# Transformer block in float32, first batch rearranged: moments by aggregate operations, input transposed by token halves, work moved between VectorE and GpSimd

## What was changed

Batch 0's moments (and batch 1's) come from `bn_aggr` and one addition of eps in place of six small operations. The transposed batch 0 lies in four banks, two for each half of the tokens, and ScalarE and VectorE split it in four 128x256 pieces instead of two of 128x512. TensorE's warm-up is 17 matmuls in place of 22. The split of `e32` (first batch) goes from VectorE to GpSimd, ahead of the rest of W2; VectorE reads the values before it quantises W2, and normalises tiles 2 and 3 of batch 1, which GpSimd did.

```diff
@@ -25,14 +25,14 @@
 FILLS, BANKS = 32, 8
 AT_NONE = (30, 31)
 ORDER = (2, 3, 0, 1, 4, 5)
-AT_X0, AT_X1 = 2, 30
+AT_X0, AT_X1 = ((2, 3), (4, 6)), 30
 
 S_COLS = [T - j * P for j in range(TT)]
 S_AT = [sum(S_COLS[:j]) for j in range(TT)]
 
 COL_B1, COL_B2, COL_F1 = 0, 6, 10
 ROW_B2V, ROW_F2, ROW_LNW, ROW_LNB = range(4)
-WARM_UP = 22
+WARM_UP = 17
 
 
 def gated_block(nc, x, x_t, x_norm_rows, w_qkv, w1t, w2t, cols, rows, out):
@@ -142,6 +142,7 @@
             sem("x_stats_made"), sem("x_var_made"), sem("x_rstd_made"), sem("xn_made"))
         x0_stats_made, x0_var_made, x0_rstd_made = (
             [sem(f"{n}{h}") for h in range(2)] for n in ("x0_stats_made", "x0_var_made", "x0_rstd_made"))
+        x1_stats_made = sem("x1_stats_made")
         b2q_beside, wq_hi_made, wq_split, wv_hi_made, wv_split, bias_read, xn1_made = (
             sem("b2q_beside"), sem("wq_hi_made"), sem("wq_split"), sem("wv_hi_made"), sem("wv_split"),
             sem("bias_read"), sem("xn1_made"))
@@ -234,7 +235,7 @@
                 sp.dma_start(out[b, t * P:(t + tiles) * P].rearrange("(t p) c -> p t c", p=P),
                              x_all[:, b, t:t + tiles]).then_inc(stored, 16)
 
-            sp.wait_ge(xT_summed, 2 * CK)
+            sp.wait_ge(xT_summed, 3 * CK)
             with sp.Fori(1, B - 1) as i:
                 spread_x_norm(i + 1)
                 store(i - 1, 0, 2, 2 * i - 1)
@@ -323,18 +324,20 @@
             def batch(i, first=False, second_last=False, last=False):
                 if first:
                     pool.wait_ge(x_rstd_made, 1)
-                    pool.wait_ge(xT_summed, CK)
+                    pool.wait_ge(xT_summed, 2 * CK)
                     pool.wait_ge(w1_quantized, 1)
                     xn1_tile(0)
                     xn1_tile(1)
                     pool.wait_ge(v_shift_made, CK + 1)
                     nc.gpsimd.tensor_scalar(row[:, ROW_B2V], row[:, ROW_B2V], v_shift[:, CK:CK + 1], None,
                                             ALU.add).then_inc(v_centred, 1)
+                    pool.wait_ge(e_made, 1)
+                    nc.gpsimd.tensor_copy(e["hi"][:], e32[:]).then_inc(e_hi_made, 1)
+                    pool.wait_ge(e_hi_made, 1)
+                    nc.gpsimd.tensor_tensor(e["lo"][:], e32[:], e["hi"][:].bitcast(FP32),
+                                            ALU.subtract).then_inc(e_split, 1)
                     pool.wait_ge(w2_quantized, 1)
-                    pool.wait_ge(e_split, 1)
                     quantise_rest()
-                    xn1_tile(2)
-                    xn1_tile(3)
                 elif not last:
                     pool.wait_ge(xT_loaded, 16 * i)
                     pool.wait_ge(x_norm_loaded, 16 * i)
@@ -413,9 +416,11 @@
                     nc.scalar.copy(xT["hi"][:, k], xT32[:, k]).then_inc(xT_hi_made, 1)
 
             weight_hi(1, 1)
-            for k in range(CK):
-                act.wait_ge(xT_summed, k + 1)
-                nc.scalar.copy(xT["hi"][:, k], bank[AT_X0 + k][:]).then_inc(xT_hi_made, 1)
+            for h in range(2):
+                half = slice(2 * h * P, 2 * (h + 1) * P)
+                for k in range(CK):
+                    act.wait_ge(xT_summed, 2 * h + k + 1)
+                    nc.scalar.copy(xT["hi"][:, k, half], bank[AT_X0[h][k]][:, half]).then_inc(xT_hi_made, 1)
 
             def fold_hi(n):
                 act.wait_ge(folded, n + 1)
@@ -487,7 +492,7 @@
                 squares(1)
                 if first:
                     for k in range(CK):
-                        act.wait_ge(xT_summed, CK + k + 1)
+                        act.wait_ge(xT_summed, 2 * CK + k + 1)
                         nc.scalar.copy(xT["hi"][:, k], bank[(AT_X1 + k) % BANKS][:]).then_inc(xT_hi_made, 1)
                 if not last:
                     silu(2, 2, 3 * i + 3)
@@ -507,10 +512,10 @@
             nc.vector.memset(ones[:], 1.0).then_inc(ones_made, 1)
             STEPS = TT + 5
 
-            def aggregate(stats, part, mean, var, steps, ready, made, tiles=slice(0, TT)):
-
-                even_mean, even_sq, odd_mean, odd_sq = (stats[:, tiles, n] for n in (1, 2, 4, 5))
-                part, mean, var = part[:, :, tiles], mean[:, tiles], var[:, tiles]
+            def aggregate(stats, part, mean, var, steps, ready, made):
+
+                even_mean, even_sq, odd_mean, odd_sq = (stats[:, :, n] for n in (1, 2, 4, 5))
+                var = var[:]
                 dve.wait_ge(steps, ready)
                 nc.vector.tensor_tensor(part[:, 0], even_mean, odd_mean, ALU.add).then_inc(steps, 1)
                 nc.vector.tensor_tensor(part[:, 1], even_mean, odd_mean, ALU.subtract).then_inc(steps, 1)
@@ -521,15 +526,28 @@
                 dve.wait_ge(steps, ready + 5)
                 nc.vector.scalar_tensor_tensor(var, part[:, 2], 1.0 / C, part[:, 3], ALU.mult, ALU.add).then_inc(made, 1)
 
+            def aggregate_tiles(tiles, steps, ready, made):
+
+                dve.wait_ge(steps, ready)
+                for t in tiles:
+                    nc.vector.bn_aggr(x_norm[:, :, t], x_stats[:, t]).then_inc(steps, 1)
+                dve.wait_ge(steps, ready + len(tiles))
+                part = slice(tiles[0], tiles[-1] + 1)
+                nc.vector.tensor_scalar(x_var[:, part], x_rstd[:, part], EPS, None, ALU.add).then_inc(made, 1)
+
             def x_statistics(b, second=False):
 
                 dve.wait_ge(x_loaded, 16 * b)
-                if not second:
-                    dve.wait_ge(xn1_made, TT)
-                    dve.wait_ge(x_norm_stored, 16 * b - 32)
+                if second:
+                    for t in range(TT):
+                        nc.vector.bn_stats(x_stats[:, t], x_all[:, b, t]).then_inc(x1_stats_made, 1)
+                    aggregate_tiles(range(TT), x1_stats_made, TT, x_var_made)
+                    return
+                dve.wait_ge(xn1_made, TT)
+                dve.wait_ge(x_norm_stored, 16 * b - 32)
                 for t in range(TT):
                     nc.vector.bn_stats(x_stats[:, t], x_all[:, b, t]).then_inc(x_stats_made, 1)
-                aggregate(x_stats, x_part, x_mean, x_var, x_stats_made, STEPS * (b - 1) + TT, x_var_made)
+                aggregate(x_stats, x_part, x_mean, x_var, x_stats_made, STEPS * (b - 2) + TT, x_var_made)
 
             def x_statistics0():
 
@@ -537,8 +555,7 @@
                     dve.wait_ge(x0_loaded[h], 16)
                     for t in (2 * h, 2 * h + 1):
                         nc.vector.bn_stats(x_stats[:, t], x_all[:, 0, t]).then_inc(x0_stats_made[h], 1)
-                    aggregate(x_stats, x_part, x_mean, x_var, x0_stats_made[h], 2, x0_var_made[h],
-                              slice(2 * h, 2 * h + 2))
+                    aggregate_tiles((2 * h, 2 * h + 1), x0_stats_made[h], 2, x0_var_made[h])
 
             def x_normalise0():
 
@@ -551,7 +568,7 @@
             def xT_lo(b, src):
 
                 for k in range(CK):
-                    dve.wait_ge(xT_hi_made, 2 * b + k + 1)
+                    dve.wait_ge(xT_hi_made, 2 * b + CK + k + 1)
                     nc.vector.tensor_tensor(xT["lo"][:, k], src[k], xT["hi"][:, k].bitcast(FP32),
                                             ALU.subtract).then_inc(xT_split, 1)
 
@@ -598,7 +615,12 @@
             x_statistics0()
             x_normalise0()
             split_weight(1, 1)
-            xT_lo(0, [bank[AT_X0 + k][:] for k in range(CK)])
+            for h in range(2):
+                half = slice(2 * h * P, 2 * (h + 1) * P)
+                for k in range(CK):
+                    dve.wait_ge(xT_hi_made, 2 * h + k + 1)
+                    nc.vector.tensor_tensor(xT["lo"][:, k, half], bank[AT_X0[h][k]][:, half],
+                                            xT["hi"][:, k, half].bitcast(FP32), ALU.subtract).then_inc(xT_split, 1)
             x_statistics(1, second=True)
             dve.wait_ge(raw1_loaded[0], 16)
             nc.vector.tensor_reduce(abs_sum[:, 0:1], raw1[:, 0], mybir.AxisListType.X, ALU.add,
@@ -665,11 +687,6 @@
                     dve.wait_ge(z_hi_made, 2 * i + k + 1)
                     nc.vector.scalar_tensor_tensor(z["lo"][:, k], bank[(AT_K + k) % BANKS][:], z_bias[:, k:k + 1],
                                                    z["hi"][:, k].bitcast(FP32), ALU.add, ALU.subtract).then_inc(z_split, 1)
-                if first:
-                    thresholds(1)
-                    quantise2()
-                    dve.wait_ge(w2_quantized, 1)
-                    e_parts()
                 for n in range(2):
                     dve.wait_ge(v_summed, 2 * i + n + 1)
                     if first and n == 0:
@@ -679,6 +696,11 @@
                                             bank[(AT_V + n) % BANKS][:].rearrange("p (t c) -> p t c", t=2),
                                             row[:, ROW_B2V:ROW_B2V + 1].broadcast_to((P, 2, C)),
                                             ALU.add).then_inc(v_read, 1)
+                if first:
+                    thresholds(1)
```

(26 more changed lines are left out.)

## The program it belongs to

```python
xn = (x - mean(x)) / sqrt(var(x) + 1e-5)
q, k, v = (gelu(xn @ W1 + b1) @ W2 + b2 for each of q, k, v)       # 256 x 256 weights
s = tril(q @ k.T / sqrt(256 * 512)) @ v
s = layernorm(s) * ln_w + ln_b
W1q = clip(round(W1 / (mean(abs(W1)) + 1e-5)), -1, 1)              # 1024 x 256, W2q likewise
g = silu(relu(xn @ W1q.T + b1) @ W2q.T + b2)
out = x + s * g
```

## The kernel as it stood

| | before |
|---|---|
| time, median of 3 (range) | 309.47 us (308.98 to 310.45) |
| profiled execution: time, span | 309.53 us, 307.8 us |
| TensorE busy (matmul) | 301.8 us, 98% of the span |
| VectorE, ScalarE, GpSimd busy | 81%, 72%, 44% |
| chain that ended last | PE 96%, DVE 2% |
| granted TensorE clock, 0 to 25 us | 1.00 |
| TensorE's warm-up matmuls | 44 passes, 1.12 to about 7.5 us |
| VectorE busy, 10.10 to 25.00 us | 14.54 of 14.90 us |
| TensorE busy, 10.10 to 25.00 us | 14.90 of 14.90 us |
| GpSimd, rest of W2 (L305, L306, L309) | 30.56 to 36.97 us |
| TensorE, first feed-forward output matmul | 37.96 us |
| GpSimd, values' remainder in batch 0 (L349) | 39.37 to 41.78 us |

### One profiled run, no edit

How to read it: one execution, slowest core, us unless ns; L and a number is a source line. 1 busy time by engine, 2 the same in 40 slices (tenths; PEclk the granted TensorE clock), 3 DMA queues, 4 the chain that set the end, 5 groups by cost and what they waited for, 6 DMA issues and landing times.

```text
span 307.8 us, 5738 instructions
## 1 busy us (share of the span) xinstructions
PE 301.8 (98%) x1878; PEld 271.2 (88%) x1878; DVE 248.7 (81%) x545; ACT 221.1 (72%) x418; POOL 134.5 (44%) x104
## 2 busy tenths in 40 slices
PE   8999999999999999999999999999999999999993
PEld 8888899889988899888997889888998889988893
DVE  4999898957989588976989669895789858596686
ACT  3687948966785857949489576877579495795862
POOL 3852955067060942429151670609515291403100
PEclk9999999999999999999999999999999999999999
DMA  7960044310006000240004100060001500020001
GB/s 246 375 200 2 0 138 136 144 63 2 1 2 204 0 0 0 60 145 0 0 0 147 58 0 0 0 205 0 0 0 24 181 0 0 0 70 3 0 2 68
DMA packets 15228, 19.06 MB, mean 62 GB/s; under 512 B 1776, under 2 KB 12528, under 8 KB 15216
## 3 DMA queue, kind: packets, MB, share of 16 engines
q1 hardware_dynamic: 14656, 18.51, 18.5%
q10 hardware_dynamic: 560, 0.40, 0.4%
HBM read 14.69 MB, written 4.22 MB: 61 GB/s over the span
## 4 chain that ended last, share of the span: by engine, by line
PE 96%; DVE 2%; ACT 0%; issue 0%; POOL 0%
PE bank L803 93%; PE bank L794 2%; PE bank L787 1%; DVE gw L721 1%; DVE gw L612 0%; DVE x_all L614 0%; DVE gw L750 0%; DVE y L727 0%; ACT xT_hi L418 0%; POOL o_rstd L354 0%; ACT o_square L476 0%; ACT o_var L479 0%; DVE ones L507 0%
## 5 line engine op out<-in xcount | busy, mean ns | idle before, releaser
L702 DVE TENSOR_TENSOR r_lo<-bank,r_hi 128x512 fp32r<-128x512 f32 x64 | 43.9, 691 | 34.3 <-ACT bank L456 34.3
L455 ACT ACTIVATE r_hi<-bank,col 128x512 fp32r<-128x512 f32 x64 | 47.0, 735 | 23.4 <-PE bank L803 23.4
L354 POOL TENSOR_TENSOR o_rstd<-o_var,neg_half 128x2 f32<-128x2 f32 x16 | 11.2, 700 | 82.4 <-ACT o_var L479 82.4
L456 ACT ACTIVATE bank<-bank,col 128x512 f32<-128x512 f32 x64 | 45.5, 711 | 0.0
L315 POOL TENSOR_TENSOR y<-y,xn 128x512 f32<-128x512 f32 x12 | 20.4, 1704 | 55.6 <-DMA y<-in_x_t 55.6
L803 PE MATMUL bank<-xT_lo,w1q 128*128 128x512 f32 x128 | 39.9, 393 | 0.0
L803 PE MATMUL bank<-xT_hi,w1q 128*128 128x512 f32 x128 | 39.9, 393 | 0.0
L463 ACT CAST s_hi<-s 128x512 fp32r<-128x512 f32 (+3 forms) x32 | 14.7, 461 | 31.5 <-DVE s L690 28.7
L434 ACT ACTIVATE g_hi<-bank,col 128x512 fp32r<-128x512 f32 x48 | 33.9, 706 | 2.0 <-PE bank L803 1.5
L803 PE MATMUL bank<-w2q,r_lo 128*128 128x256 f32 x256 | 35.0, 279 | 0.0
L803 PE MATMUL bank<-w2q,r_hi 128*128 128x256 f32 x256 | 34.3, 276 | 0.0
(11 more groups left out here) (133 smaller groups left out, 704.8 us busy)
## 6 DMA issues: line engine op xcount, KB each, us to landing
out<-x_all SPq DMA_DIRECT2D x15, 256.0 KB, 3.2
x_all<-in_x SPq DMA_DIRECT2D x7, 512.0 KB, 3.6
xn<-x_norm_rows SPq DMA_DIRECT2D x6, 512.0 KB, 4.1
y<-in_x_t SPq DMA_DIRECT2D x6, 512.0 KB, 4.5
x_all<-in_w1t SPq DMA_DIRECT2D x2, 512.0 KB, 7.7
x_all<-in_w2t SPq DMA_DIRECT2D x1, 1024.0 KB, 10.5
row<-in_rows SPq DMA_DIRECT2D x1, 512.0 KB, 4.8
x_all<-in_x SPq DMA_DIRECT2D x1, 256.0 KB, 3.0
```

The source lines that it names most:

```text
L354: nc.gpsimd.tensor_tensor(o_rstd[:, half], o_var[:, half], neg_half[:, half], ALU.pow).then_inc(o_rstd_made, 1)
L455: nc.scalar.activation(r["hi"][:, f], pre[:], ACT.Relu, bias=b1)
L456: nc.scalar.activation(pre[:], pre[:], ACT.Relu, bias=b1).then_inc(f1_whole, 1)
L702: nc.vector.tensor_tensor(r["lo"][:, f], bank[(AT_F1 + f) % BANKS][:], r["hi"][:, f].bitcast(FP32), ALU.subtract).then_inc(r_split, 1)
```

## Forecast, written ahead of the run

The prediction took TensorE to set the end, so only an earlier start, less the wait at the value products, could gain: 309.47 - 0.9 + 0.7 = 309.27 us, say 309.2 us, range 308.3 to 310.2 us.

## Measured

The kernel needs nearly the same time, 0.32% less.

| | before | after |
|---|---|---|
| median (range), 13 runs each, same chips | 309.71 us (308.98 to 310.50) | 308.88 us (308.38 to 309.62) |
| ratio to before, 95% interval | 1 | 0.9968 (0.9957 to 0.9979) |
| profiled execution: time, span | 309.53, 307.8 us | 308.97, 307.2 us |
| first projection starts | 10.10 us | 9.26 us |
| first value matmul | 23.43 us | 23.34 us |

The account below looks back on a forecast made before the run.

Parts of the forecast that it names:

- TensorE sets the end, and only an earlier start can gain: Whole kernel: up to 47 us TensorE's only wait for a product is before its first projection; late moves gain nothing.
- The start 0.9 us earlier: First projection, 10.10 to near 9.2 us: VectorE's last normalisation ends near 7.9 us, about 0.7 us of ScalarE copies left.
- The give-back at the value products: Value products need all six first-layer remainders; the chain from W1's landing hardly moves, so TensorE waits about 0.7 us.
- 0.2 us would be kept: At the value products: of the 0.9 us earlier start, 0.2 us remains after the wait for the last remainder.
- The slower side: GpSimd's rest of W2 2 us later, costing about 1.5 us, 311.0 us; slower by over 0.5%: chance 0.05.

## Looking back

### Why the prediction held in time and missed in size

**Main cause.** The kernel is faster because TensorE starts its first projection (the first product of batch 0) earlier, and what it does from there is almost unbroken work. The start-up part of the change alone (moments by aggregates, the transposed input by token halves, shorter warm-up) took 308.77 us against 309.58 us of before, ratio 0.9971, with the whole change at 0.9968; the late moves alone gave 1.0009. Before, in its own profile and in those of two kernels with the same start, the start was held by the end of TensorE's warm-up, which is filler (22 matmuls on ones). The change cuts the warm-up, makes the tiles ready early enough for that to count, and takes 0.40 us from the way between the first transpose and the projection (2.49 to 2.09 us), as ScalarE has two 128x256 copies behind the last transpose (0.65 us) in place of two of 128x512 (1.07 us).

With only the warm-up cut from 22 to 17 matmuls the ratio was 0.9987 (0.9971 to 1.0004; the medians alone give 0.9977), and with everything but that cut 0.9982 (0.9969 to 0.9995). So both parts seem to contribute, and neither reaches the whole. The interval of the warm-up alone reaches 1, so its share rests on the profiles more than on its own timing, and the split is no finer than that. The aggregates and the token halves were not timed one without the other.

- **TensorE sets the end, and only an earlier start can gain: right.** Behind the start it waited for nothing up to 47 us except once, for the last remainder, and the late moves of work between VectorE and GpSimd, done alone, gave a ratio of 1.0009 (0.9995 to 1.0024).
- **The start 0.9 us earlier, as VectorE normalises the tiles of the input sooner and ScalarE copies them by halves: right in size, half right in its way.** In this pair of profiles it was 10.10 to 9.26 us, 0.84 us. The last tiles were normalised 0.51 us earlier, but in the kernel before, TensorE had not waited for tiles: from first transpose to ScalarE's copy it took 1.36 us (7.61 to 8.97 us), as in a kernel where the tiles had long been ready (9.05 to 10.41 us). The 0.84 us are 0.44 us from the earlier end of the warm-up, with the first transpose at 7.17 in place of 7.61 us, and 0.40 us from the token halves.
- **The give-back at the value products (the products that make v, behind the six first-layer products): right as a mechanism.** TensorE waited 0.59 us for the last remainder (`lo` part) of the first layer, where 0.7 us was forecast, and the chain went back to the landing of W1, 13.93 us. Before, these products began 13.33 us after the first projection, in the changed kernel 14.08 us, so 0.75 us was given back; with W1 loaded one transfer earlier 13.43 us, 0.10 us given back.
- **Wrong: that 0.2 us would be kept.** The sum said 309.47 - 0.9 + 0.7 = 309.27 us; the measured step is 0.83 us between medians, four times as much. The sum took both of its terms from one execution each, and both vary.
- **The slower side did not come.** GpSimd's rest of W2 was to be ready 2 us later and to cost 1.5 us; from the numbers given, 36.97 + 2 - 37.96, that is 1.0 us and not 1.5. Its last operation started at 35.51 us and took 1.85 us, so it ended at 37.36 us, for a first use at 38.01 us. It moved by 0.4 us only: before, it had to wait for VectorE's split of `e` and began at 30.56 us; now that split is done by GpSimd, it waits for W2's quantisation itself and begins at 30.93 us.

The measured 308.88 us lies in the range of 308.3 to 310.2 us, but so does the time before; the range was too wide to tell a gain of 0.2 us from one of 0.8 us, and does not confirm the sum.

**Where the profile pair misleads.** From the sum `d` of batch 0 to that of batch 7 TensorE took 287.93 - 33.74 = 254.19 us before and 287.34 - 33.79 = 253.55 us after: 0.64 us less. Two kernels whose code is that of before in this stretch took 253.76 us (only the load order changed) and 254.40 us (only the warm-up changed), and the late moves alone 253.51 us without a gain in time. So a difference of 0.64 us here is within what single executions show, and the pair's lower span is no sign of a gain in these batches. The pair set a quick warm-up before (10, 11, 11 passes in the three microseconds from 4 us) beside a slower one after (7, 8, 11) and a late landing of W1, and so hid most of the gain of the start.

The times of the executions fit this. Of the 71 of the kernel before, 28 took over 310.0 us; of the 37 of the three kernels with the whole new start, none did. The two profiles of the old start with the long warm-up, 8.09 and 8.03 us, took 310.30 and 310.52 us, the one with 6.65 us took 309.53 us.

How often an execution has the long warm-up is open: only profiled executions show it, and the times alone do not prove it. Why W1 ahead of W1v did not lower the median, though it removed the wait, is open too: the give-back may be nearer 0.24 than 0.75 us in most executions, and a cost elsewhere or the noise of the median could hide the rest.

### What to carry to other kernels

When TensorE is busy from its start to the end, the gain of a faster start-up is the shift of its first real matmul, less what the next late input takes back, if the start was held by what was made faster; walk forward from the new start until an input that did not move blocks it. Count a warm-up as work on the path, and see in more than one execution when it ends: filler in front of the first real matmul is on the critical path as soon as the data can be there first. A difference of a third of a per cent should not be located by one profile of each kernel; put one part of the change at a time into kernels of their own and time them.

### What was not expected of the hardware

The warm-up's pace, at 128x128 float32 passes, steps up at a time that differs between executions: 10 to 11 passes in each microsecond from 4 us on in one, 6 to 7 until 7 us in another, after the same work, and between the two in the other profiles. It moved the end of 44 passes from about 7.8 to 9.2 us (1.12 + 6.65 and 1.12 + 8.09). The granted clock reads 1.00 in both stretches, so this rise of the pace has to be read from the count of passes.

The landing of W1 varied by 0.63 us between two kernels with the same loads, and moved the value products by as much.
